# One norm in place of two at the start of a grouped-query layer, with a three-slot rotation and identity transposes ahead of it

## What was changed

Both norms become one (`GqaNorm`), inside the block of `gqa_phase`. From the mean and the variance of the residual it computes two factors: that of the LayerNorm, with which GpSimd later writes the residual `y` in the first eight units, and that of both norms together, with which VectorE writes the tiles to transpose. It goes by sequence: the second is normed while the first is projected. ScalarE writes `hT_hi` straight from the transposed bank, VectorE `hT_lo`. The rotation has three slots, and its low parts alternate between VectorE and GpSimd. All weights of the first eight heads are loaded and split in the start, those of the first key head ahead of the others. The last projections are added to `y` one bank at a time. TensorE first transposes the identity 48 times into a bank that nothing reads. The diff is cut to its core.

```diff
-GQA_START = [("k", 0, 0), ("q", 0), ("v", 0), ("v", 1), ("q", 1), ("v", 2), ("k", 0, 1), ("v", 3), ("q", 2), ("v", 4),
-             ("k", 1, 0), ("v", 5), ("k", 1, 1), ("v", 6), ("k", 2, 0), ("v", 7), ("s", 0), ("k", 2, 1), ("s", 1),
-             ("k", 3, 0), ("s", 2), ("k", 3, 1), ("s", 3)]
+
+GQA_START = [("k", 0, 0), ("q", 0), ("v", 0), ("q", 1), ("v", 1), ("n", 1), ("q", 2), ("v", 2), ("k", 1, 0), ("v", 3),
+             ("k", 0, 1), ("v", 4), ("k", 1, 1), ("v", 5), ("k", 2, 0), ("v", 6), ("s", 0), ("k", 2, 1), ("v", 7),
+             ("s", 1), ("k", 3, 0), ("s", 2), ("k", 3, 1), ("s", 3)]
...
+GQA_SLOTS = 3
...
+    def moments(self, dve, b):
         c = self.c
...
+        for t in range(QT * b, QT * b + QT):
+            dve.bn_stats(self.stats[:, t, :], c.x[:, t, :]).then_inc(self.stat.sem, 1)
+        for t in range(QT * b, QT * b + QT):
+            dve.wait_ge(self.stat.sem, self.stat.at(t + 1))
+            dve.bn_aggr(self.mv[:, t, :], self.stats[:, t, :]).then_inc(self.aggr.sem, 1)
+        dve.wait_ge(self.aggr.sem, self.aggr.at(QT * b + QT))
+        var = self.mv[:, QT * b:QT * b + QT, 1]
+        dve.tensor_scalar(self.sd[:, b, 0:QT], var, LN_EPS, None, ALU.add).then_inc(self.first.sem, 1)
+        dve.wait_ge(self.first.sem, self.first.at(b + 1))
+        dve.scalar_tensor_tensor(out=self.sd[:, b, QT:2 * QT], in0=self.sd[:, b, 0:QT], scalar=RMS_EPS, in1=var,
+                                 op0=ALU.mult, op1=ALU.add).then_inc(self.both.sem, 1)
+
+    def root(self, act, b):
+        act.wait_ge(self.both.sem, self.both.at(b + 1))
+        act.activation(self.sd[:, b, :], self.sd[:, b, :], ACT.Sqrt).then_inc(self.rooted.sem, 1)
+
+    def apply(self, dve, b):
+        c = self.c
+        dve.wait_ge(self.rooted.sem, self.rooted.at(b + 1))
+        dve.reciprocal(self.rstd[:, b, :], self.sd[:, b, :]).then_inc(self.inverted.sem, 1)
+        dve.wait_ge(self.inverted.sem, self.inverted.at(b + 1))
+        for t in range(QT):
+            dve.tensor_scalar(self.xn[:, QT * b + t, :], c.x[:, QT * b + t, :], self.mv[:, QT * b + t, 0:1],
+                              self.rstd[:, b, QT + t:QT + t + 1], ALU.subtract, ALU.mult).then_inc(self.normed.sem, 1)
+
+    def residual(self, pool, y, t):
+
+        b = t // QT
+        pool.wait_ge(self.inverted.sem, self.inverted.at(b + 1))
+        pool.tensor_scalar(y[:, t, :], self.c.x[:, t, :], self.mv[:, t, 0:1], self.rstd[:, b, t % QT:t % QT + 1],
+                           ALU.subtract, ALU.mult).then_inc(self.y_done.sem, 1)
+
+    def turn(self, pe, b):
+        pe.wait_ge(self.lo_done.sem, self.lo_done.at(KT * b))
+        for t in range(QT):
+            pe.wait_ge(self.normed.sem, self.normed.at(QT * b + t + 1))
+            for kt in range(KT):
+                ins = pe.transpose(self.banks[kt][:, t * P:(t + 1) * P], self.xn[:, QT * b + t, kt * P:(kt + 1) * P],
+                                   self.c.ident[:, :])
+        ins.then_inc(self.turned.sem, 1)
+
+    def hi(self, act, b):
+        act.wait_ge(self.turned.sem, self.turned.at(b + 1))
+        act.wait_ge(self.weighed.sem, self.weighed.at(16))
+        for kt in range(KT):
+            act.activation(self.part(self.c.hT_hi, b, kt), self.banks[kt][:, :], ACT.Copy, scale=self.wcol[:, kt:kt + 1]
+                           ).then_inc(self.hi_done.sem, 1)
+
+    def lo(self, dve, b):
+        for kt in range(KT):
+            dve.wait_ge(self.hi_done.sem, self.hi_done.at(KT * b + kt + 1))
+            dve.scalar_tensor_tensor(out=self.part(self.c.hT_lo, b, kt), in0=self.banks[kt][:, :],
+                                     scalar=self.wcol[:, kt:kt + 1], in1=self.part(self.c.hT_hi, b, kt).bitcast(F32),
+                                     op0=ALU.mult, op1=ALU.subtract).then_inc(self.lo_done.sem, 1)
...
-        temps = [(spare[:, 0, :], spare[:, 1, :]), (first.prob[1][:, 0:SEQ], first.prob[1][:, SEQ:2 * SEQ])]
+
+        temps = [(spare[:, 0, :], spare[:, 1, :]), (spare[:, 2, :], spare[:, 3, :]),
+                 (a.prob[1][:, 0:SEQ], a.prob[1][:, SEQ:2 * SEQ])]
...
         def before(n):
 
-            return n - 2 if n < N_START else n - 1
+            if n < N_START:
+                return n - GQA_SLOTS
+            return n - 1 if n > N_START else (N_START - 1) // GQA_SLOTS * GQA_SLOTS
 
         def temp(n):
-            return temps[n % 2 if n < N_START else 0]
+            return temps[n % GQA_SLOTS if n < N_START else 0]
 
         def bank(n):
             return (X, *acc)[n % 3] if n < N_START else X
 
+        def on_pool(n):
+
+            return n < N_START and n % 2 == 1
...
             def _(sp):
-                for n in range(4):
-                    load_wo(sp, n)
-                for n in range(4, GQA_REP):
+                cols = lambda w: c.dram[w].rearrange("(k p) m -> p k m", p=P)
+                sp.dma_start(wk_raw[:, :, K_PARTS[0]], cols("L0_ffn_Wk")[:, :, K_PARTS[0]]).then_inc(wk_in[0].sem, 16)
+                sp.dma_start(norm.wcol[:, :], c.dram["L0_ffn_ln1_w"].rearrange("(k p) -> p k", p=P),
+                             allow_slow_non_contiguous=True).then_inc(norm.weighed.sem, 16)
+                load_wq(sp, 0)
+                sp.dma_start(wv_raw, cols("L0_ffn_Wv")).then_inc(wv_in.sem, 16)
+                load_wq(sp, 1)
+                for dst, src in ((cos, "gqa_cos"), (sin, "gqa_sin"), (eye16, "eye16"), (mask16, "mask16")):
+                    sp.dma_start(dst[:, :], c.dram[src]).then_inc(tables.sem, 16)
+                sp.dma_start(wk_raw[:, :, K_PARTS[1]], cols("L0_ffn_Wk")[:, :, K_PARTS[1]]).then_inc(wk_in[1].sem, 16)
+                for n in range(2, GQA_REP):
                     load_wq(sp, n)
+                for n in range(N_START):
+                    wait_low(sp, n)
+                for n in range(GQA_REP):
                     load_wo(sp, n)
                 for n in range(GQA_REP, GQA_HEADS):
                     load_wq(sp, n)
...
             def _(pe):
                 a.open(pe, "pe")
-                pe.wait_ge(tables.sem, tables.at(64))
+
+                for _ in range(48):
+                    pe.transpose(X[:, 0:P], c.ident[:, :], c.ident[:, :])
+                norm.turn(pe, 0)
                 for job in GQA_START:
-                    if job[0] == "v":
+                    if job[0] == "n":
+                        norm.turn(pe, 1)
+                    elif job[0] == "v":
                         values_pe(pe, job[1])
                     elif job[0] == "s":
+                        if job[1] == 0:
+                            pe.wait_ge(tables.sem, tables.at(64))
+                            pe.wait_ge(norm.lo_done.sem, norm.lo_done.at(KT * BATCH))
                         scores(pe, 0, job[1])
                     else:
                         rotate_pe(pe, job)
 
                 pe.wait_ge(v_lo_done.sem, v_lo_done.at(TILES))
                 pe.wait_ge(a.cleared.sem, a.cleared.at(4))
-                pe.wait_ge(k_lo_done.sem, k_lo_done.at(len(GQA_KEYS)))
+                for n in range(N_START - 2, N_START):
+                    wait_low(pe, n)
...
+                wk_hi_split(act, 0)
+                wq_hi_split(act, 0)
+                norm.root(act, 0)
+                wv_hi_split(act)
+                wq_hi_split(act, 1)
+                norm.hi(act, 0)
+                norm.root(act, 1)
+                wk_hi_split(act, 1)
+                wq_hi_split(act, 2)
+                rotated = []
                 for job in GQA_START:
-                    if job[0] == "v":
+                    if job[0] == "n":
+                        norm.hi(act, 1)
+                    elif job[0] == "v":
                         values_act(act, job[1])
                     elif job[0] == "s":
                         a.exp(act, 0, 0, job[1])
                     else:
                         rotate_swap(act, job)
-                        if late:
-                            rotate_hi(act, late)
-                        late = job
-                rotate_hi(act, late)
+                        if rotated:
+                            rotate_hi(act, rotated[-1])
+                        rotated.append(job)
+                        if len(rotated) in range(3, 8):
+                            wq_hi_split(act, len(rotated))
+                rotate_hi(act, rotated[-1])
...
+                norm.moments(dve, 0)
+                norm.apply(dve, 0)
+                norm.moments(dve, 1)
+                dve.wait_ge(norm.weighed.sem, norm.weighed.at(16))
+                norm.lo(dve, 0)
+                norm.apply(dve, 1)
                 a.clear_unseen(dve)
                 dve.wait_ge(tables.sem, tables.at(64))
                 rotated = []
-                made_values = 0
                 for job in GQA_START:
-                    if job[0] == "v":
+                    if job[0] == "n":
+                        norm.lo(dve, 1)
+                    elif job[0] == "v":
                         if job[1] >= 1:
```

(145 more changed lines are left out.)

32 lines of the change are left out of this document (16 added, 16 removed).

## The program it belongs to

```python
def _layernorm(x, axis=-1, eps=1e-05):
    m = jnp.mean(x, axis=axis, keepdims=True)
    v = jnp.var(x, axis=axis, keepdims=True)
    return (x - m) / jnp.sqrt(v + eps)
...
    def _L0_ffn_ref(hidden_states, ln1_w, ln2_w, Wq, Wk, Wv, Wo, Wr, expert_bias, Wg, Wu, Wd, Wsg, Wsu, Wsd):
        H, NH, KVH, HD = 256, 32, 4, 128
        resid = hidden_states
        h = _rmsnorm(hidden_states, ln1_w)
        q = _rope((h @ Wq).reshape(B, S, NH, HD), pos)
        k = _rope((h @ Wk).reshape(B, S, KVH, HD), pos)
        v = (h @ Wv).reshape(B, S, KVH, HD)
        ...
        attn = jax.nn.softmax(scores, axis=-1)            # causal, 8 query heads on one key head
        o = jnp.einsum('bhqk,bkhd->bqhd', attn, v).reshape(B, S, NH * HD) @ Wo
        x = resid + o
        ...                                               # then a mixture of 32 experts
    x = x + _L0_attn_a_ref(_layernorm(x), ...)
    x = x + _L0_ffn_ref(_layernorm(x), ...)
    x = x + _L0_attn_b_ref(_layernorm(x), ...)
    x = x + _L0_ffn_ref(_layernorm(x), ...)
```

## Where the time went without the edit

| | |
|---|---|
| median of three runs | 2730.49 us |
| profiled execution | 2731.99 us, span 2730.2 us |
| mean granted TensorE clock | 0.944 |
| PE busy (matmul) | 2471.8 us, 91% |
| DVE busy | 1859.4 us, 68% |
| ACT busy | 1503.1 us, 55% |
| POOL busy | 1313.2 us, 48% |

### Profiler output for the unedited kernel

One profiled execution on the slowest core, in us unless ns is written; L12 is line 12 of the kernel. 1 busy time (PEld: TensorE's weight loads), 2 busy tenths in 40 slices (PEclk: granted clock), 3 DMA queues, 4 the chain that ended last, 5 costly groups with the idle time before them and its releaser, 6 DMA issues. The chain is left out here.

```text
span 2730.2 us, 48785 instructions
## 1 busy us (share of the span) xinstructions
PE 2471.8 (91%) x14504; PEld 2067.4 (76%) x14504; DVE 1859.4 (68%) x4001; ACT 1503.1 (55%) x3727; POOL 1313.2 (48%) x1350
## 2 busy tenths in 40 slices
PE   5999999669999999789996999957999999969998
PEld 2788888558888888678885676746888888858887
DVE  5788888657777777645555555576777777745555
ACT  2566666357777776533332445445777777623333
POOL 2566666256757575223333333345666666513332
PEclk8999999789999999989998798978999999979999
DMA  1000000100000000023331000010000000013332
GB/s 34 14 9 13 9 13 7 45 6 27 28 5 28 5 15 1 13 89 109 108 108 45 1 1 1 0 42 20 24 18 15 19 15 3 1 50 111 111 109 83
DMA packets 100044, 92.47 MB, mean 34 GB/s; under 512 B 12018, under 2 KB 89122, under 8 KB 99876
## 3 DMA queue, kind: packets, MB, share of 16 engines
q1 hardware_dynamic: 99876, 90.45, 10.5%
HBM read 89.09 MB, written 1.32 MB: 33 GB/s over the span
## 5 line engine op out<-in xcount | busy, mean ns | idle before, releaser
L299 POOL TENSOR_TENSOR f0g_prob<-f0g_prob,f0g_rinv 128x128 f32<-128x128 f32 (+3 forms) x256 | 213.6, 834 | 184.1 <-DVE f0g_rinv L292 183.8
L299 POOL TENSOR_TENSOR f1g_prob<-f1g_prob,f1g_rinv 128x128 f32<-128x128 f32 (+3 forms) x256 | 213.7, 835 | 183.8 <-DVE f1g_rinv L292 183.5
L286 ACT ACTIVATE f1g_prob<-f1g_S,f1g_negmax 128x128 f32<-128x128 f32 (+3 forms) x256 | 135.9, 531 | 127.1 <-DVE f1g_negmax L276 126.1
L286 ACT ACTIVATE f0g_prob<-f0g_S,f0g_negmax 128x128 f32<-128x128 f32 (+3 forms) x256 | 135.9, 531 | 127.0 <-DVE f0g_negmax L276 126.0
L1623 POOL TENSOR_TENSOR f0e_scaled<-f0e_gate,f0e_weight 128x512 f32<-128x512 f32 x66 | 85.2, 1291 | 240.0 <-ACT f0e_gate L1610 237.1
L1623 POOL TENSOR_TENSOR f1e_scaled<-f1e_gate,f1e_weight 128x512 f32<-128x512 f32 x66 | 85.1, 1290 | 239.9 <-ACT f1e_gate L1610 237.0
L299 POOL TENSOR_TENSOR a_prob<-a_prob,a_rinv 128x512 f32<-128x512 f32 x128 | 133.1, 1040 | 132.2 <-DVE a_rinv L292 129.3
L326 DVE TENSOR_TENSOR f1g_pt_lo<-f1g_T,f1g_pt_hi 128x128 fp32r<-128x128 f32 (+3 forms) x256 | 123.4, 483 | 69.1 <-ACT f1g_pt_hi L320 69.0
L326 DVE TENSOR_TENSOR f0g_pt_lo<-f0g_T,f0g_pt_hi 128x128 fp32r<-128x128 f32 (+3 forms) x256 | 123.4, 482 | 69.2 <-ACT f0g_pt_hi L320 69.2
L299 POOL TENSOR_TENSOR b_prob<-b_prob,b_rinv 128x128 f32<-128x128 f32 (+3 forms) x128 | 91.7, 719 | 135.9 <-DVE b_rinv L292 135.8
L276 DVE TENSOR_REDUCE f0g_negmax<-f0g_S 128x1 f32<-128x128 f32 (+3 forms) x256 | 122.0, 477 | 10.1 <-PE f0g_S L271 10.0
(11 more groups left out here) (476 smaller groups left out, 9736.6 us busy)
## 6 DMA issues: line engine op xcount, KB each, us to landing
f0e_weight<-w_table SPq DMA_DIRECT2D x33, 512.0 KB, 3.6
f1e_weight<-w_table SPq DMA_DIRECT2D x33, 512.0 KB, 3.6
hT<-in_L_ffn_Wo SPq DMA_DIRECT2D x64, 128.0 KB, 2.0
f0g_wq_raw<-in_L_ffn_Wq SPq DMA_DIRECT2D x32, 128.0 KB, 2.3
f0m_raw<-in_L_ffn_Wg SPq DMA_DIRECT2D x32, 128.0 KB, 2.1
f0m_raw<-in_L_ffn_Wu SPq DMA_DIRECT2D x32, 128.0 KB, 2.2
f0m_raw<-in_L_ffn_Wd SPq DMA_DIRECT2D x32, 128.0 KB, 2.1
f1g_wq_raw<-in_L_ffn_Wq SPq DMA_DIRECT2D x32, 128.0 KB, 2.2
```

What stands on the lines that cost most here:

```text
L286: act.activation(self.prob_part(par, t, 0, self.used(t)), self.S[t % 2][:, 0:self.used(t)], ACT.Exp, bias=bias[:, n], accum_out=self.rowsu ...
L299: pool.tensor_tensor(part, part, self.rinv[:, n].broadcast_to([P, w]), ALU.mult).then_inc(self.normed.sem, 1)
```

## Forecast, written ahead of the run

A serial start, not TensorE's work, was taken to bound the kernel where the change acts. Savings of 13 and 11 us made 24 us a layer, 48 us for two layers: 2683 us, between 2667 and 2702.

## Timing with the edit

Faster: a run takes 1.5% less time than it did.

The kernel takes 2691.15 us after the change (median of four runs, 2690.44 to 2691.94), against 2731.27 us before on the same chip. The ratio is 0.9852, 95% interval 0.9835 to 0.987: faster by 40 us. The profiled executions took 2731.99 us before and 2690.44 us after, with spans of 2730.2 and 2688.6 us.

What follows compares the result with a forecast made beforehand.

Steps and rivals of the forecast that it cites:

- the two terms of the sum: In each grouped-query layer: 13 us saved before the first projection, 11 us between it and the units.
- A norm and a phase boundary less, and half of the tokens: 13 us.: First statistics to first projection: estimated 10 us in place of 23.4, saving 13 us a layer.
- The identity transposes cost nothing as long as they end before the first tile.: Start, TensorE: 48 transposes take 10 us or less; 1 us of delay allowed, paid for by faster projections.
- A third slot and shared low parts take the rotations from 4 to 3 us: 11 us saved.: First projection to units: most of a copy's 1.66 us wait goes; 11 us saved over 11 rotations a layer.
- The units change only by eight residual writes.: Units, over half of the span: no change expected except eight residual writes on GpSimd.
- The rival: Start gains nothing from the slot; residuals and weight loads delay 128 units by 0.4 us each: 2755 us; slower given 2%.

## Afterwards

### Why the prediction was right in its number, and wrong in one of its two terms

The time was forecast as 2683 us, within 2667 to 2702, and it was 2691.15 us. Of the 48 us forecast 40 came. But of the two terms of the sum only the first was right; the second came to nothing, and a term that the prediction had left out stood in for it. That the number was near is luck.

**The main cause.** The change is worth about 21 us a layer in the traces, in three parts. The single norm, begun on half of the tokens, brings the first projection forward, from 23.4 and 23.6 us after the first statistics to 13.0 and 10.6 us: 11.6 us a layer. This part is read from the traces; no run put the two norms back. The splits of the weights of heads 4 to 7 into high and low parts leave the first four units, where TensorE waited four times for a low part, 9.6 us in all: the units go from 558.4 us to 547.4 and 548.3, or 10.6 us a layer. With these splits alone put back the units took 557.8 and 558.9 us again and the kernel 2696.68 us. The third part, the stretch from the first projection to the units, is a loss of 1.2 us a layer: the third slot is worth 5.6 us there while these splits stand in the units, and the splits, moved into it, take 6.8.

**"A norm and a phase boundary less, and half of the tokens: 13 us."** Right in mechanism, and nearly in size: 10.3 and 12.9 us. Part of it is moved and not saved, because the second half of the tokens is now normed behind the first projection: between the third and the fourth product with the cosine, where this norm stands in the order, 5.3 us go by in the first layer (537.68 to 542.97 us), against 2.7 before (548.60 to 551.32). The estimate of 10 us from statistics to projection left out that ScalarE, in order, first waits for two loads of weights and then loads its table (1.28 us), so that the root comes at 521.84 us although VectorE's sums are ready at 518.27. With the root first, and no identity transposes, the first projection came 10.2 and 9.3 us after the statistics, against 10.9 and 12.2 us with the transposes left out alone; the kernel took 2685.26 us against 2690.1, a difference within the noise of the two ratios. On the activation tables the Trainium skill ("ScalarE: Activation LUTs", section "What ACT_TABLE_LOAD costs") gives a load of about 1283 ns and a drain of about 1380 ns for every switch to a different set. The trace agrees on the load and shows no drain here: the load begins 0.02 us after the cast ahead of it ends, and the root starts 1.29 us after the load does.

**"The identity transposes cost nothing as long as they end before the first tile."** The cost was right, 2690.1 us without them; the condition did not hold. In the first layer they took 7.79 us and ended at 524.25, after the first tile was normed and before the last was, at 525.74. In the second they ended 0.8 us after the last tile was normed. That faster projections behind them would pay for a delay was wrong: in the first layer the granted clock rose from 0.50 to 1.00 under them, TensorE was then nearly idle for 3 us until the low parts were there, and it projected at 0.50; in the second it fell to 0.50 behind the first product. That activity raises the clock and idleness lowers it is also what the Trainium skill says ("TensorE: Matmul & The Clock Gate", section "What's actually happening"). The rows of this case agree, and show in addition that this warm-up, ahead of one more wait, was lost for the projections but for one product.

**"A third slot and shared low parts take the rotations from 4 to 3 us: 11 us saved."** This step failed. From the first projection to the units it took 49.2 and 48.8 us before and 50.1 and 50.3 us after. The 4 us were read from one pair of copies: over the first eight rotations of the first layer the products with the cosine came 3.4 us apart on the mean (541.95 to 565.55 us), so that 3 us would have saved 0.4 on each of these and not 1. After the change they came 3.7 us apart (532.61 to 558.32), and 3.0 us with the splits of heads 4 to 7 put back in the units (531.32 to 552.07). The slot does take away the wait it was meant for: with these splits in the units the stretch took 43.6 and 43.4 us with three slots, and 48.9 and 49.2 us with two. That is 5.6 us a layer, half of the 11. With two slots the stretch was as long as before, though it now holds the norm of the second half; what the shared low parts are worth alone was not run.

The text ahead of the prediction says that all weights of the first eight heads are split in the start; the prediction priced that at nothing. The splits of heads 4 to 7 cost 6.8 us a layer there, because the low part of a head's weights closes a ring over three queues that each engine works through in order: product with the sine on GpSimd (1.3 us), sum on VectorE (0.7), high part on ScalarE (0.6), high part of a head's weights behind it (0.4), low part of these weights on GpSimd (0.7), and only then the next product with the sine; 3.7 us of work and the hand-overs. With the low part of the weights moved one rotation back in GpSimd's queue, and nothing else changed, the stretch took 45.2 and 45.6 us and the kernel 2683.86 us. The 2 us that are left to the 43.5 with the splits in the units were not taken apart.

**"The units change only by eight residual writes."** Wrong, by 10.6 us a layer in the kernel's favour. The wait for the low part of the weights stood in the profile before as a line of its own, 9.6 us in four waits. With the stalls the clock was lower as well: over the first 32 us from the second unit the granted clock was 0.78 before, 0.95 after, and 0.79 with the splits put back in the units. This term, left out, replaced the 11 us of the failed one, and that is why the number was near.

**The rival: a start bound by GpSimd and VectorE that gains nothing from the slot, and residual writes and loads that slow every unit by 0.4 us.** Its first half came true in its number, since the stretch did not get shorter, but not by its mechanism: the same work on GpSimd in another order took 4.8 us a layer less. Its second half did not come. With the splits back in the units and the eight writes (1.23 us each on GpSimd) among them the units took 557.8 and 558.9 us, against 558.4 before.

### What to carry to other kernels

When work moves out of a steady stage into a start, price it at both ends: take the waits it caused from the old place, and follow every in-order queue of the new one to see whether it closes a ring. A ring across engines can hold a pipeline that has buffers enough, and then it is the order that breaks it: here a split placed one step later in one queue was worth 4.8 us a layer on top of the third slot. Take a period from many turns and not from one pair. Before an engine is kept busy to raise its clock, look for the next wait behind it.

### What the runs showed of the hardware

An instruction of GpSimd can hold up one of VectorE for all of its length, even one of VectorE with a single large operand. The four normed tiles of the first sequence took 3.42 us in the first layer, beside GpSimd's split of the value weights (2.52 us, from 523.07), and 1.38 us in the second, where that split came only at 1762.71. Three of the four tiles took 0.41 us in the first layer too; the one that began at 523.3, just behind the split's begin, took 2.45 us and ended 0.15 us after it. GpSimd's split in the first layer, and VectorE's tiles in the second:

```profile
523.07 2.52 POOL L1205 TENSOR_TENSOR f0g_pt_lo<-f0g_prob,f0g_pt_hi 128x1024 fp32r<-128x1024 f32 x1 [1.74 <-ACT f0g_pt_hi L1201]
1761.44 1.38 DVE L973 TENSOR_SCALAR f_y<-x_resid,f1gn_mv,f1gn_rstd 128x256 f32<-128x256 f32 x4
```

This difference of 2.0 us is most of the 2.4 us by which the first projection comes earlier in the second layer. In the kernel without identity transposes it is the other way round: 1.38 us in the first layer, with GpSimd's split begun near their end, and 3.41 us in the second, beside it, and there the first projection comes later in the second layer (12.2 against 10.9 us). In the changed kernel and the five others with the root in its old place, two layers each, the tiles took 3.41 to 3.51 us in the five layers in which this split began 1.01 us or less behind the first tile, and 1.38 us in the other seven, where it began 1.05 us or more behind it. The Trainium skill ("GPSIMD Engine Reference", section "1. Specifications") says that GpSimd shares its interfaces to SBUF with VectorE, with contention for instructions of VectorE in a 2-port mode or with two inputs in SBUF. The rows agree that VectorE is held up; in which mode these tiles ran no run here shows, and no run took GpSimd's split away.
